# Retention attention by token chunks in place of per-token states, in a fused attention and expert kernel

**Trace summary.** How to read it: one execution, slowest core, us unless ns; L and a number is a source line. 1 busy time by engine, 2 the same in 40 slices (tenths; PEclk the granted TensorE clock), 3 DMA queues, 4 the chain that set the end, 5 groups by cost and what they waited for, 6 DMA issues and landing times.

```text
span 58.4 us, 1252 instructions; the slowest of 8 cores (57.7 to 58.4 us)
## 1 busy us (share of the span) xinstructions
PE 51.9 (89%) x370; PEld 44.2 (76%) x370; DVE 38.8 (66%) x125; ACT 31.6 (54%) x99; POOL 37.6 (64%) x65
## 2 busy tenths in 40 slices
PE   1969999999989999997999999999999999999200
PEld 2727999855743656696899989999999999999100
DVE  0255899969999899999782836392052553395940
ACT  4501151260730889863977998578654564692400
POOL 5899117998999990591006777886949658973000
PEclk9999999999999999999999999999999999999999
DMA  0699998930000000000000000000000000000022
GB/s 0 185 276 175 229 257 265 284 129 0 0 0 0 0 0 17 0 0 0 6 0 0 0 0 11 6 0 0 0 0 0 0 0 11 0 0 0 6 84 90
DMA packets 1158, 2.97 MB, mean 51 GB/s; under 512 B 128, under 2 KB 384, under 8 KB 1152
## 3 DMA queue, kind: packets, MB, share of 16 engines
q1 hardware_dynamic: 1152, 2.89, 17.8%
HBM read 2.63 MB, written 0.26 MB: 50 GB/s over the span
## 4 chain that ended last, share of the span: by engine, by line
PE 59%; DVE 24%; issue 6%; POOL 5%; DVEq 1%; ACT 0%; POOLq 0%
PE state L624 7%; DVE qs L897 5%; PE state L556 4%; PE state L557 4%; PE state L613 4%; PE state L558 4%; PE bank_k L468 4%; PE bank_v L624 3%; DVE ret_sb L911 3%; PE state L489 3%; POOL centre L1057 3%; PE bank_m L624 2%; PE bank_q L556 2%; PE bank_k L556 2%; DVE xm L952 2%
## 5 line engine op out<-in xcount | busy, mean ns | idle before, releaser
L765 ACT ACTIVATE cbc<-state 128x256 f32<-128x256 f32 x16 | 6.2, 385 | 5.6 <-PE state L613 5.6
L790 POOL TENSOR_TENSOR kv<-qk,v 128x512 f32<-128x512 f32 x7 | 7.4, 1078 | 2.6 <-ACT v L662 2.5
L489 PE MATMUL state<-kv,upto_now 128*128 128x512 f32 x16 | 7.7, 593 | 0.0
L1170 POOL TENSOR_TENSOR hid<-part,cbc 128x256 f32<-128x256 f32 x8 | 5.8, 733 | 1.8 <-DVE part L1006 0.8
L1170 POOL TENSOR_TENSOR part<-sil,cbc 128x256 f32<-128x256 f32 x8 | 5.8, 737 | 1.6 <-ACT cbc L765 1.0
L1006 DVE TENSOR_TENSOR hid<-state,part 128x256 f32<-128x256 f32 x8 | 3.2, 421 | 4.8 <-PE state L558 3.1
L624 PE MATMUL state<-w_down,hid 128*128 128x128 f32 x36 | 5.8, 278 | 0.0
L556 PE MATMUL state<-xm_hi,w_up 128*128 128x256 f32 x18 | 5.7, 318 | 0.0
L613 PE MATMUL state<-comb_t,sel 128*128 128x256 f32 x16 | 5.4, 337 | 0.0
L897 DVE TENSOR_TENSOR qs<-state,qk 128x1024 f32<-128x1024 f32 x4 | 4.9, 1214 | 0.6 <-PE state L489 0.6
L557 PE MATMUL state<-xm_hi,w_up 128*128 128x256 f32 x18 | 5.1, 281 | 0.0
(11 more groups left out here) (203 smaller groups left out, 165.3 us busy)
## 6 DMA issues: line engine op xcount, KB each, us to landing
g_in<-in_gates SPq DMA_DIRECT2D x1, 584.0 KB, 8.0
u_in<-in_ups SPq DMA_DIRECT2D x1, 576.0 KB, 9.1
w_down<-in_downs SPq DMA_DIRECT2D x1, 576.0 KB, 10.2
third<-in_third SPq DMA_DIRECT2D x1, 320.0 KB, 5.9
second<-in_second SPq DMA_DIRECT2D x1, 257.0 KB, 3.1
first<-in_first SPq DMA_DIRECT2D x1, 256.0 KB, 3.0
result<-x SPq DMA_DIRECT2D x2, 128.0 KB, 1.9
```

The costliest lines, as they stand in the source:

```text
L489: mm(state[r][:, half(h)], upto_now[:, :], kv[b][r][h][:, :], start=True, stop=True).then_inc(sems["pre_ps"], 1)
L765: activate(cbc[j][:, :], bank_c[:, 0:N], Copy).then_inc(sems["cbc_done"], 1)
L790: return engine.tensor_tensor(kv[b][r][h][:, :].rearrange("p (h v u) -> p h v u", v=DH, u=DH), k.unsqueeze(2).broadcast_to([P, HH, DH, DH] ...
L1170: tt(dst[:, :], other[:, :], cbc[n - 1][:, :], ALU.mult).then_inc(weight_used(b, n)[0], 1)
```

**Old kernel.**

- median of 3 runs: 60.27 us (60.19 to 61.52)
- the profiled execution's own time: 60.41 us
- its span in the profile: 58.4 us (cores 57.7 to 58.4)
- TensorE busy: 51.9 us (89%), 370 instructions
- VectorE busy: 38.8 us (66%), 125 instructions
- ScalarE busy: 31.6 us (54%), 99 instructions
- GpSimd busy: 37.6 us (64%), 65 instructions
- granted TensorE clock: full in every slice

**Computes.**

```python
x0 = layernorm(x)                            # over channels
Q, K, V = x0 @ WQ, x0 @ WK, x0 @ WV          # (b, s, 16 heads, 8)
Q, K = xpos_rotate(Q), xpos_rotate(K)        # pairs of channels turned by an angle of the position
QK = einsum('bihd,bjhd->bhij', Q, K)
D = scale[h] ** (i - j) if i >= j else 0     # causal decay, scale = 1 - 2 ** (-5 - h)
R = einsum('bhij,bjhd->bihd', QK * D, V)
R = group_norm(R, gamma, beta, heads=16)     # each head of each token by itself
x = x + layernorm(R @ WO)
# 16 experts of 64 hidden units, the best two of each token, and one shared expert of 128
y = layernorm(x)
x = x + layernorm(sum_k combine[k] * down_k(silu(gate_k(y)) * up_k(y)) + shared(y))
```

**Change tried.** The attention goes from states per token to scores per chunk. Weights of keys and queries are projected channels-first, twice (as they are and with the channels of each pair swapped), so the rotation is one product with a table and one sum. Scores of 64 tokens against 64 are taken in array tiles of 32 rows (four heads) by 64 columns; the queries are copied four times with all but one head of each 32 rows set to zero (`widen`). The scores pass through a causal mask from PSUM to SBUF (`mask`), and the value products run in array tiles of 64 rows by 32 columns (`follow`). Masked key-value sums carry the earlier chunks (`sum_kv`, `mask_kv`, `carry`). The decay is folded into the values. The group norm works channels-first: head variances by a product with `same_head`, the roots spread back by a product with the identity. PSUM is laid out as four banks per half; the first six gate and the first six up products of the experts share one bank each. The outer products, prefix products, state multiplications and reductions are gone, as are the warming products in row and column tiles. The turning tables arrive by a load of their own from ScalarE's queue.

```diff
-HALVES = 2
-OUTER_ON_DVE = ((0, 0, 1),)
-TABLE_ON_DVE = ((0, 0), (0, 1))
+CHUNKS = 2
+CH = P // CHUNKS
+ROWS = 32
+GROUPS = P // ROWS
+SLOTS = ROWS // DH
+MASK_ON_POOL = ()
+SLOT_ON_DVE = ((0, 0), (0, 1))
+ONE_GATE, ONE_UP = 6, 6
...
+        warm.0 warm.0 warm.0 spread_table.0 warm.0 spread_table.1 warm.0 centre_w.1 centre_wv centre_w.0 project.0.1
+        project.0.0 project_v.0 project.1.0 centre_wo turn_k.0 meet.0 sum_kv.0 project_v.1 project.1.1 carry.0
+        follow.0.0 follow.0.1 turn_k.1 head_var.0 project_beta.0.1 sum_kv.1 project_beta.0.0 warm.1 spread_rstd.0
+        meet.1 project_out.0.0 project_out.0.1 warm.1 carry.1 warm.1 follow.1.0 warm.1 follow.1.1 project_beta.1.1
+        turn_xm.0.0 warm.1 head_var.1 turn_xm.0.1 warm.1 project_beta.1.0 route.0 gate.0.0 spread_rstd.1 gate.0.1
...
+        banks = [[pairs[2 * b + n // 2][:, n % 2 * 512:n % 2 * 512 + 512] for n in range(4)] for b in range(B)]
+        up_banks = (banks[0][0], banks[1][0])
+        gate_banks = (banks[0][1], banks[1][1])
...
             def project(b, n):
...
-                    m = mm(bank_qk[n][:, tile(r)], channels[b][:, tile(r)], wqk[n][:, :], start=True, stop=True)
+                for c in range(2):
+                    m = mm(banks[b][n][:, c * R * P:(c + 1) * R * P], wqk[n][:, c, :], channels[b], start=True, stop=True)
...
-            def prefix(b, r, h):
...
-                mm(state[r][:, half(h)], upto_now[:, :], kv[b][r][h][:, :], start=True, stop=True
-                   ).then_inc(sems["pre_ps"], 1)
...
+            def meet(b):
...
                 for r in range(R):
+                    for g in range(GROUPS):
+                        for c in range(CHUNKS):
+                            m = mm(banks[b][g][rows(c, CH), r * SLOTS * CH:(r + 1) * SLOTS * CH],
+                                   k_t[b][rows(g, ROWS), r, rows(c, CH)], q_wide[b][rows(g, ROWS), r, :, rows(c, CH)],
+                                   start=True, stop=True)
+                        if r == R - 1:
+                            m.then_inc(sems["s_ps"], 1)
...
+            def carry(b):
...
+                for c in range(1 - b, CHUNKS):
+                    for r in range(R):
+                        mm(banks[b][c][:, r * CH:(r + 1) * CH], kv_in[b][:, c, r, :], q_t[b][:, r, rows(c, CH)],
+                           start=(r == 0), stop=False, skip_group_check=True)
+
+            def follow(b, part):
+
+                for g in rows_of(part):
+                    pe.wait_ge(*masked(b, g))
                 for r in range(R):
+                    for s in range(SLOTS):
+                        for g in rows_of(part):
+                            for c in range(CHUNKS):
+                                m = mm(banks[b][c][rows(g, ROWS), r * CH:(r + 1) * CH],
+                                       v_wide[b][rows(c, CH), r, s * P + g * ROWS:s * P + (g + 1) * ROWS],
+                                       met[b][rows(c, CH), g, (r * SLOTS + s) * CH:(r * SLOTS + s + 1) * CH],
...
+            def head_var(b):
...
+                    m = mm(banks[b][2][:, r * H:(r + 1) * H], gn_sq[b][:, r, :], same_head[:, 0::DH], start=True, stop=True)
...
+            def spread_rstd(b):
...
+                    m = mm(banks[b][0][:, tile(r)], gn_w[b][:, r, :], ident[:, :],
+                           start=True, stop=True)
...
+            def widen(b, s):
...
+                activate(q_wide[b][:, :, s, :], q_t[b][:, :, :], Copy, scale=slot[:, s:s + 1]).then_inc(sems["slot_act"], 1)
...
-            def apply(b, r):
...
-                    i = tt(qs[:, r, :].rearrange("p (h v u) -> p h v u", v=DH, u=DH + 1)[:, :, :, 0:DH],
-                           state[r][:, :].rearrange("p (h v u) -> p h v u", v=DH, u=DH),
-                           heads(qk[b][QUERIES][:, r, :]).unsqueeze(2).broadcast_to([P, H, DH, DH]), ALU.mult)
...
-            def reduce(b, r):
...
-                nc.vector.tensor_reduce(result(b, r), terms if b else terms[:, :, 0:DH], AX, ALU.add
-                                        ).then_inc(summed(b, r)[0], 1)
...
+            def mask(b, g):
+                dve.wait_ge(sems["s_ps"], upto("s_ps", b, g + 1))
+                dve.wait_ge(sems["const_causal"], 2)
+                tt(met[b][:, g, :].rearrange("p (n t) -> p n t", t=CH), banks[b][g].rearrange("p (n t) -> p n t", t=CH),
+                   causal[:, :].unsqueeze(1).broadcast_to([P, R * SLOTS, CH]), ALU.mult).then_inc(sems["mask_dve"], 1)
...
-            def rotate_pool():
...
-            def outer_pool(b, r, h):
...
+            def spread_v(b, r):
...
+                tt(in_slots(b, r), v[b][:, r, :].rearrange("p (g s v) -> p g s v", g=GROUPS, s=SLOTS),
+                   decay.unsqueeze(3).broadcast_to([P, GROUPS, SLOTS, DH]), ALU.mult).then_inc(sems["v_wide_done"], 1)
```

More of the change, by code:

```diff
@@ L56, in constants @@
     scale = (1.0 - 2.0 ** (-5.0 - np.arange(H))).astype(np.float64)
[L59 to L65, removed]
+    both = np.zeros((2, DH, S))
+    both[0, 0::2] = cos.T
+    both[0, 1::2] = cos.T
+    both[1, 0::2] = -sin.T
+    both[1, 1::2] = sin.T
+    turns = np.zeros((DH, P + B * 2 * P))
+    turns[:, 0:P] = np.tile(np.eye(DH), H)
+    turns[:, P:] = both.reshape(2, DH, B, P).transpose(1, 2, 0, 3).reshape(DH, -1)
+    from_middle = scale[None, :] ** (S // 2 - np.arange(S)[:, None])
+    decay = np.stack([from_middle, from_middle ** 2], axis=1)
     def by_row(a):
@@ L71, in constants @@
     count = np.broadcast_to(np.arange(E), (P, E))
-    return by_row(both), by_row(decay), count
+    slot = np.arange(P)[:, None] % ROWS // DH == np.arange(SLOTS)[None, :]
+    return turns.astype(np.float32), by_row(decay), count, slot
 STAGES = dict(
     pe="""
[L78 to L91, removed]
@@ L95 @@
[L95 to L99, removed]
@@ L153, in pb @@
             return ctx.enter_context(nc.psum_tensor(name, [P, 512], fp32))
+        turns8 = sb("turns8", [DH, P + B * 2 * P])
         first = sb("first", [P, 2 * D + R * P])
-        wk_in, wv_in = first[:, 0:D], first[:, D:2 * D]
+        wqk_in = (first[:, 0:D], first[:, D:2 * D])
         widths = dict(SMALL)
@@ L160, in build @@
         second = sb("second", [P, D + R * D + sum(widths.values())])
-        wq_in = second[:, 0:D]
+        wv_in = second[:, 0:D]
         third = sb("third", [P, 2 * R * D + D])
         wo_in = third[:, 2 * R * D:]
-        rot = sb("rot", [P, B, 2, 2, D])
+        rot = each("rot", B, [P, 2, P])
         ones = sb("ones", [P, P])
@@ L167, in build @@
         centre = sb("centre", [P, P])
+        causal = sb("causal", [P, CH])
         upto_now = sb("upto_now", [P, P])
         same_head = sb("same_head", [P, P])
-        aff, count, rbias, turns, decays = (second[:, starts[n]:starts[n] + widths[n]] for n, _ in SMALL)
+        aff, count, rbias, slot, decays = (second[:, starts[n]:starts[n] + widths[n]] for n, _ in SMALL)
+        decays = decays.rearrange("p (b n h) -> p b n h", b=B, n=2)
         g_in = sb("g_in", [P, E + UNITS * P])
@@ L196, in build @@
         v = each("v", B, [P, R, D])
[L197 to L205, removed]
-        gn_sq = each("gn_sq", B, [P, R, D])
-        gn_v, gn_y, gn_s = (each(n, B, [P, R * H]) for n in ("gn_v", "gn_y", "gn_s"))
-        ret_n = each("ret_n", B, [P, R, D])
+        v_wide = each("v_wide", B, [P, R, SLOTS * SPAN])
+        turned = [each(f"turned{n}_", B, [P, 2, R, P]) for n in range(2)]
+        k_t = each("k_t", B, [P, R, P])
+        q_t = each("q_t", B, [P, R, P])
+        q_wide = each("q_wide", B, [P, R, SLOTS, P])
+        k_tok = each("k_tok", B, [P, R, D])
+        kv_in = each("kv_in", B, [P, CHUNKS, R, D])
+        met = each("met", B, [P, GROUPS, 2 * SLOTS * P // 2])
+        met_raw = each("met_raw", B, [P, GROUPS, 2 * SLOTS * P // 2])
+        ret_raw = each("ret_raw", B, [P, R, P])
+        gn_sq = each("gn_sq", B, [P, R, P])
+        gn_e, gn_v, gn_s, gn_y = (each(n, B, [P, R, H]) for n in ("gn_e", "gn_v", "gn_s", "gn_y"))
+        gn_w = each("gn_w", B, [P, R, D])
         ret_t = each("ret_t", B, [P, R, P])
@@ L339, in tile, with masked, scores_read @@
+        def masked(b, g):
+            here = (b, g) in MASK_ON_POOL
+            same = [(c, n) for c in range(B) for n in range(GROUPS) if ((c, n) in MASK_ON_POOL) == here]
+            return sems["mask_pool" if here else "mask_dve"], same.index((b, g)) + 1
+        def scores_read(b, g):
+            if (b, g) in MASK_ON_POOL:
+                return sems["s_sb"], [m for m in MASK_ON_POOL].index((b, g)) + 1
+            return masked(b, g)
         def tile(t):
             return slice(t * P, t * P + P)
-        def table(b, n):
-            here = (b, n) in TABLE_ON_DVE
-            same = [(c, m) for c in range(B) for m in (KEYS, QUERIES) if ((c, m) in TABLE_ON_DVE) == here]
-            return sems["table_dve" if here else "table_pool"], same.index((b, n)) + 1
@@ L360, in heads, with which, last_user, in_slots @@
+        def which(m, alone):
```

(100 more changed lines are left out.)

522 lines of the change are left out of this document (219 added, 303 removed).

**Effect.** The kernel now needs 10.2% more time.

| | before | after |
|---|---|---|
| median | 60.23 us (60.07 to 61.52, 4 runs) | 68.01 us (66.38 to 69.70, 4 runs) |
| ratio, 95% interval | | 1.102 (1.096 to 1.108) |
| profiled span, core by core | 57.7 to 58.4 us | 63.3 to 64.0 us on six cores, 67.7 and 67.8 on two |
| TensorE busy, core 6 | 51.9 us, 370 instructions | 55.5 us, 662 instructions |
| VectorE busy, core 6 | 38.8 us | 35.9 us |

A forecast was written before the change was run, and what follows sets the result against it. VectorE was taken to set the pace until the experts at 28.1 us, then TensorE. About 3 us less VectorE work, minus about 1 us of hand-overs, starts the experts near 26.2 us: 60.3 - 1.9 = 58.4 us, range 55.7 to 62.3.

The forecast's parts named there:

- the sum itself: Start of the expert stage: near 26.2 us instead of 28.1, the end moving along, so 60.3 - 1.9 = 58.4 us.
- VectorE gets about 3 us shorter: VectorE before the experts: 10.2 us removed; 5.4 us of masks, 1.1 us rotation and 0.8 us copies added.
- a mask of 512 elements: VectorE, eight masks added: 0.68 us each, 5.4 us, taken between 0.42 us for 256 elements and 1.21 for 1,024.
- The price of the small products: TensorE's 160 score and value passes: 0.08 us each, 12.8 us per half, or 6 us if shorter columns halve it.
- the way to the other side: Value products run serially at 0.08 us before the first half's experts: stage start near 30.5 us, 62.5 us; slower had chance 0.30.
- New hand-overs cost about 1 us: Before the experts: head variance and spreading the roots over TensorE take about 1 us of VectorE's 3 us saving.
- the experts' end moves as their start moves: Expert stage, where TensorE is full: left almost alone, so its end shifts as its start does, 1.9 us earlier.
- The single banks: Experts' first six gate and up products sharing a bank: could cost some tenths of a us in either case.

**Why the prediction was wrong.**

The prediction was 58.4 us, faster, in a range up to 62.3 us. Measured were 66.4 us against 60.2 us.

**The main cause.** The changed kernel loses 6.2 us because the road to the experts is longer, at two places, while the experts themselves take about as long as before. First, the many tiny value products, which stand on that road in both halves (those of the second half ahead of the turning of the first half's rows for the router): with half of them left out the kernel took 63.8 us, 2.6 us less. Of this some 1.1 us is a gap inside the first half's group that no semaphore explains. Second, the late start of the attention: table products stand ahead of the weights while TensorE works at half its later pace. With these moved behind the weights and two more warming products in the wait, the kernel with half of the value products took 61.8 us, 2.0 us less again; how much of this each of the two edits gave was not separated. Together that is 4.6 of the 6.2 us. The remaining 1.3 us to the 60.5 us of the kernel before on that chip were not split further; the other half of the value products is in it (leaving out one more quarter gave 0.6 us).

**The step that failed** is the sum itself: it took the experts' start to follow VectorE's work alone, 3 us less of it and 1 us more of hand-overs, which put that start at 26.2 us. It held no term for the value products and none for the road to the attention. The experts started at 32.7 us.

**That VectorE gets about 3 us shorter** was right as a sum (38.8 to 35.9 us busy; a mask of 512 elements took 0.68 us as forecast) and wrong as a step: the prediction took it for time on the path. Once the four state products and reductions are gone VectorE waits, at 3.98 busy of 5.70 us up to 28.1 us, where it had been full. What then sets the time, by the trace, is a chain of hand-overs between engines, in which the work removed from VectorE counts little.

**That the road to the attention stays as it was** was never said, but the sum holds no term for it. The first projection starts at 8.99 us instead of 5.48. Two table products at 1.2 us each stand ahead of the weights, which without them in front were centred from 4.1 us on, and weights and projections are twice as wide. By the first score product 2.4 us of these are left. TensorE's slow pace at the start is not new: in the kernel before, passes of 128 columns take 0.21 us up to 10.3 us as well. The change put more work into that stretch. The diff showed all of it: the order of the products, and widths of 256 for 128 columns.

**The price of the small products** was put at 0.08 us a pass, 12.8 or at best 6 us per half, and then left out of the sum; it served only as the way to the other side. Measured: 120 value passes in 1.78 us, 15 ns each, and the 32 score passes of a half in 1.1 us. The tiles do run side by side. The 0.08 us came from passes of 128 columns at the slow pace of the start; later in the same kernel eight such passes took 0.36 us from the first start to the start of the next group (23.22 to 23.58), 0.045 us each, and the value passes have half the columns. But the group of 128 passes in the first half took 3.2 us, because TensorE stood still for 1.09 us inside it. So the price of a pass was far too high, and leaving the products out of the sum was the error all the same: they lie on the path, not beside the masks.

**"New hand-overs cost about 1 us"** fits, as far as the traces tell. From the last value product to the output projection there are 5.0 us (20.16 to 25.19): squares, head variance, sum, root, reciprocal, copy, spreading, scaling. In the kernel before, the same road from the end of the last reduction to the output projection took 4.2 us for the first sequence (15.95 to 20.16) and 3.2 for the second (18.97 to 22.16), so 0.8 to 1.8 us are new. For 1.6 us of the 5.0 (22.48 to 23.60, 24.67 to 25.19) the chain waits while TensorE works off other products that stand ahead in its order. An order that puts the first half first on both engines made the time longer, though (cores at full clock 65.9 to 66.2 us instead of 63.3 to 64.0), so that order was no remedy; whether another would be stays open.

**That the experts' end moves as their start moves** held: start 4.6 us later, end 4.9 us later. **The single banks** were to cost some tenths; with two banks from the second product on, cores at full clock had spans of 63.0 to 64.1 us, the same, so they cost nothing that shows. **The strongest way to the other side** named the value products standing before the experts, a stage start of 30.5 us and 62.5 us. The direction and the place were right. The reason held only in part: the passes do not run one after another at 0.08 us, and the start of 32.7 us lay beyond since the late front was missing.

The Trainium skill (TensorE: Matmul & The Clock Gate, "What's actually happening") states that TensorE's default is throttled and that activity releases it. The runs agree by their durations: passes of 128 columns take 0.21 us at the start and 0.11 later, and two more warming products, with the tables moved, brought the change of pace forward. The granted clock in the profile prints 1.00 for the first microseconds too and does not show this. With tables moved and no such products four passes of the first projections took 1.87 us instead of 1.03, and nothing was gained.

**What to carry to other kernels.**

A saving on the busiest engine is time only while that engine stays the one that is waited for: draw the new chain from load to the next full stage, product by product, and price its front as well as its middle. A new group of products that is priced must also be placed: on the path it belongs in the sum. A price read at one pace and width does not hold at another. At the start TensorE products took twice their later time here; moving what is not needed first behind the weights gained nothing by itself, and with the wait for the load filled as well it gained 2.0 us. Where the orders of two engines are fixed, an order changed on one alone can cost much: here cores at full clock took 66.7 to 67.1 us instead of 63.3 to 64.0.

**What the hardware showed that was not expected.**

**A gap inside a dense row of tiny products.** After the first half's first 120 value passes and as many weight loads, 1.78 us in all, TensorE stood still for 0.82 to 1.37 us on all eight profiled cores of the changed kernel, before the last 8 passes. With half of the value products left out, 64 passes in the group, there was no gap; nor is there one in the second half, whose 128 passes stand in two groups of 64 with a warming product between. The Trainium skill (Runtime: NRT & Kernel Launch, "Instruction fetch mechanics") states that instructions come in blocks of 16 KiB, which is 256 instructions, and that crossing to the next is mostly hidden. The profile's instruction queue agrees with the size: it moved 5 packets, 0.08 MB, against 3 packets and 0.05 MB before and 4 packets and 0.07 MB with half of the value products, and the first half's group holds 256 instructions. That the fetch is the cause of the gap was not tried, and stays open.

**Passes closer than 25 ns.** The Trainium skill (TensorE: Matmul & The Clock Gate, "Wait — 56ns, not 53.3ns?") states that starts of products never come closer than about 25 ns. For the value products, in array tiles of 64 rows by 32 columns, they came 15 ns apart on average here (120 in 1.78 us), weight loads included; the measurement decides.

**A granted clock that falls in mid-kernel.** On core 1 of the profiled execution the granted clock (the first figure behind the five engines) falls to half behind the value products:

```profile
17.00:20.00 3.00, 3.00 (x130) 2.78 (x128) 3.00 (x8) 2.08 (x6) 1.72 (x2) 1.00 0.02 5
20.00:22.40 2.40, 1.17 (x23) 0.72 (x14) 0.94 (x2) 0.82 (x4) 2.12 (x3) 1.00 0.00 0
22.40:25.00 2.60, 2.60 (x14) 2.38 (x14) 0.85 (x4) 2.40 (x7) 0.00 (x0) 0.56 0.03 6
25.00:28.10 3.10, 3.10 (x20) 2.65 (x28) 0.79 (x2) 0.23 (x1) 1.55 (x1) 0.50 0.00 0
```

1.00 is 2.4 GHz and 0.50 is 1.2 GHz. Before it fell TensorE had been busy for only 1.17 of 2.40 us; the idle rest holds the gap of 1.09 us. The core ended at 67.8 us instead of 63.3. With half of the value products, where the gap is gone, no core's mean clock was below 0.984 in four executions, against 0.944 here. The gap alone does not decide, though: core 6 has one of 1.09 us as well, cores 0, 4 and 5 one of 1.37 us, and their clock stayed full there.
